# Graph attention on eight cores: one attention moved behind a later tile, narrower sums, a limit on gathers in flight

**Trace summary.** One profiled execution on the slowest core, in us unless ns is written; L12 is line 12 of the kernel. 1 busy time (PEld: TensorE's weight loads), 2 busy tenths in 40 slices (PEclk: granted clock), 3 DMA queues, 4 the chain that ended last, 5 costly groups with the idle time before them and its releaser, 6 DMA issues.

```text
span 285.6 us, 2594 instructions; the slowest of 8 cores (251.0 to 285.6 us)
## 1 busy us (share of the span) xinstructions
PE 138.5 (49%) x575; PEld 83.3 (29%) x575; DVE 157.5 (55%) x734; ACT 117.8 (41%) x185; POOL 112.1 (39%) x121
## 2 busy tenths in 40 slices
PE   0387686495134039900630396498003549505550
PEld 0376475221000016300520252252003545304330
DVE  0699999779404171549600846716683565535731
ACT  2277899997336565720000837351000020071114
POOL 2243224120877437817784000377374874000000
PEclk9999997959655555775555589557755556965595
DMA  6999899995899999999434491021021021001000
GB/s 127 304 325 243 230 333 339 354 303 237 221 280 321 330 334 320 311 334 332 169 46 25 157 367 64 11 46 29 6 53 20 18 45 18 0 0 55 0 2 20
DMA packets 16701, 48.05 MB, mean 168 GB/s; under 512 B 3528, under 2 KB 5206, under 8 KB 16684
## 3 DMA queue, kind: packets, MB, share of 16 engines
q1 hardware_dynamic: 12444, 38.93, 42.5%
q0 software_dynamic: 4096, 8.74, 12.6%
q10 hardware_dynamic: 144, 0.20, 0.3%
HBM read 44.86 MB, written 4.88 MB: 174 GB/s over the span
## 4 chain that ended last, share of the span: by engine, by line
DVE 37%; PE 21%; issue 13%; another core or an unknown queue 11%; DMA 10%; ACT 5%; POOL 1%; ACTq 0%; DVEq 0%; SPq 0%; POOLq 0%
PE po L698 8%; DVE cand L902 5%; DMA table<-H 4%; DVE bn L824 4%; PE keys L646 3%; DMA X<-in_x 3%; DVE rbn L845 3%; PE pt L721 3%; DVE spare L909 3%; PE pt L742 2%; DMA adjbuf<-in_adj 2%; DVE lefts L910 2%; ACT L490 2%; DVE top L910 2%
## 5 line engine op out<-in xcount | busy, mean ns | idle before, releaser
L477 ACT ACTIVATE signs<-adjbuf,neg_tiny 128x1024 bf16<-128x1024 f32 x64 | 69.8, 1141 | 39.6 <-PE keys L646 14.7
L446 POOL DMA_INDIRECT X<-table,idx x50 | 51.2, 1025 | 52.0 <-DVE idx L937 39.3
L646 PE MATMUL keys<-signs,packw 128*128 128x512 bf16 x128 | 47.9, 516 | 19.0 <-ACT signs L477 14.4
L446 POOL DMA_INDIRECT GG<-table,idx x30 | 30.8, 1027 | 28.1 <-DMA table<-H 12.5
L902 DVE MAX8 cand<-keys 128x8 f32<-128x64 f32 x128 | 17.6, 216 | 19.5 <-PE keys L646 14.2
L646 PEld LDWEIGHTS keys<-signs,packw 128*128 128x128 bf16 x128 | 13.4, 121 | 47.0 <-ACT signs L477 24.0
L561 ACT ACTIVATE prob<-lg 128x144 f32<-128x144 f32 (+1 forms) x3 | 0.9, 309 | 55.5 <-DVE lg L1015 37.7
L732 PE MATMUL pt<-vmaxima,back 128*128 128x12 f32 x16 | 3.9, 372 | 33.6 <-DVE vmaxima L981 17.2
L424 POOL TENSOR_SCALAR X<-X,nmean 128x128 f32<-128x128 f32 x14 | 10.5, 756 | 22.4 <-DVE nmean L830 22.4
L709 PE MATMUL pt<-more,ltri 128*128 128x9 bf16 (+1 forms) x3 | 0.6, 187 | 36.3 <-DVE more L949 36.3
L824 DVE BATCH_NORM_STATS2 bn<-X 128x6 f32<-128x128 f32 x64 | 13.2, 275 | 8.6 <-DMA X<-in_x 8.6
(11 more groups left out here) (178 smaller groups left out, 307.4 us busy)
## 6 DMA issues: line engine op xcount, KB each, us to landing
adjbuf<-in_adj SPq DMA_DIRECT2D x64, 512.0 KB
table<-H POOLq DMA_DIRECT2D x8, 532.0 KB, 10.8
X<-in_x SPq DMA_DIRECT2D x8, 512.0 KB, 11.9
X<-table,idx POOLq DMA_INDIRECT x50
GG<-table,idx POOLq DMA_INDIRECT x30
out<-o SPq DMA_DIRECT2D x1, 384.0 KB, 2.8
packw<-in_packw SPq DMA_DIRECT2D x1, 256.0 KB
weights<-in_weights ACTq DMA_DIRECT2D x1, 196.0 KB, 7.8
```

The lines of the kernel that those rows point to most:

```text
L446: nc.gpsimd.indirect_dma_start(buf[:, k, :], None, table, bass.IndirectOffsetOnAxis(ap=index[:, k:k + 1], axis=0), bounds_check=N - 1, oob ...
L477: nc.scalar.activation(signs[:, n % SIGN_RING, :], adjbuf[:, n % ADJ_RING, :], ACT.Sign, bias=neg_tiny[:, :]).then_inc(signed, 1)
L646: last = nc.tensor.matmul(keys[:, t % 2, half * 512:(half + 1) * 512], packw[:, c * BPC + k, :], signs[:, n % SIGN_RING, at:at + 512], sta ...
```

**Old kernel.**

- median of 3 runs: 289.46 us (288.99 to 291.4)
- profiled execution: 287.51 us, span of its slowest core (3) 285.6 us
- spans of cores 0 to 3: 279.0, 284.9, 273.5, 285.6 us
- spans of cores 4 to 7: 251.0, 254.7, 257.6, 253.3 us
- busy on core 3: VectorE 157.5 us, TensorE 138.5 us, ScalarE 117.8 us, GpSimd 112.1 us

**Task.**

```python
h = relu(layernorm(x))
v = logmap0(h)                       # a factor per node
h = (v @ W.T).reshape(n, 4, 32)      # 4 heads
e_l, e_r = einsum(h, a_l), einsum(h, a_r)
logits = leaky_relu(e_l[:, None] + e_r[None, :], 0.2)   # kept where adj + eye > 0
attn = softmax(logits, axis=1)
out = silu(einsum(attn, h) + bias)
x = x + expmap0(out)
```

**Patch.** The attention of group 0 moves by one tile: VectorE does it after the lists of tile 5 and the lanes of group 1, and reduces its sums (`keep_sums`, taken out of `attend`) only after the lists of tile 6. The points in TensorE's and ScalarE's order move with it: the ranks and the tells of a group stand behind chunks 0 and 1 of a tile, the maxima behind chunk 2 and the rest of group 0's attention behind chunk 4 of tile 6. A tile's sums take two 128-column slots of `po` in place of four, so four tiles fit and TensorE waits for a reduction four tiles back. GpSimd waits, before each gather from the third of a list on, until the gather two before it has landed; two semaphores per list count the even and the odd ones. A new list starts without such a wait on the list before it.

```diff
-    LANES_IN, ATTEND_IN = (3, 6, None), (5, None, None)
+    LANES_IN, ATTEND_IN = (3, 6, None), (6, None, None)
+    RANK_IN, TELL_IN, MAXIMA_IN, LARGEST_IN = 0, 1, 2, 4
...
+        def sums_of(t):
+
+            return po[:, t % 4 // 2, t % 2 * 2 * D:(t % 2 + 1) * 2 * D]
...
             def fetch(buf, index, done):
                 for k in range(index.shape[1]):
+
+                    if k >= 2:
+                        pool.wait_ge(done[k % 2], 16 * (k // 2))
                     nc.gpsimd.indirect_dma_start(
                         buf[:, k, :], None, table, bass.IndirectOffsetOnAxis(ap=index[:, k:k + 1], axis=0),
-                        bounds_check=N - 1, oob_is_err=False).then_inc(done, 16)
+                        bounds_check=N - 1, oob_is_err=False).then_inc(done[k % 2], 16)
...
-                if t in ATTEND_IN and c == 3:
+                if t in ATTEND_IN and c == LARGEST_IN:
                     probs(ATTEND_IN.index(t))
...
             def sums(t, j, back_j):
 
-                if t >= 2:
-                    pe.wait_ge(sums_kept, t - 1)
+                if t >= 4:
+                    pe.wait_ge(sums_kept, t - 3)
                 pe.wait_ge(weighted, t + 1)
 
-                for k in range(0, NEAR, 4):
-                    w = min(4, NEAR - k)
-                    nc.tensor.matmul(po[:, t % 2, 0:w * D].rearrange("p (g c) -> p g c", g=w), ident[:, :],
-                                     rows_of(t)[:, k:k + w, 0:D], start=(k == 0), stop=False)
-                nc.tensor.matmul(po[:, t % 2, 2 * D:3 * D], ident[:, :], selfp[:, j, :], start=False, stop=False)
-                nc.tensor.matmul(po[:, t % 2, 3 * D:4 * D], back_j, vsum[:, :], start=False, stop=True) \
-                    .then_inc(summed, 1)
+                to = sums_of(t)
+                for k in range(0, NEAR, 2):
+                    nc.tensor.matmul(to.rearrange("p (g c) -> p g c", g=2), ident[:, :], rows_of(t)[:, k:k + 2, 0:D],
+                                     start=(k == 0), stop=False)
+                nc.tensor.matmul(to[:, 0:D], ident[:, :], selfp[:, j, :], start=False, stop=False)
+                nc.tensor.matmul(to[:, D:2 * D], back_j, vsum[:, :], start=False, stop=True).then_inc(summed, 1)
...
-                if t in LANES_IN and c == 1:
+                if t in LANES_IN and c == RANK_IN:
                     rank(LANES_IN.index(t))
-                if t in LANES_IN and c == 3:
+                if t in LANES_IN and c == TELL_IN:
                     tell(LANES_IN.index(t))
-                if t in ATTEND_IN and c == 1:
+                if t in ATTEND_IN and c == MAXIMA_IN:
                     move_maxima(ATTEND_IN.index(t))
-                if t in ATTEND_IN and c == 3:
+                if t in ATTEND_IN and c == LARGEST_IN:
                     move_largest(ATTEND_IN.index(t))
                     attend(ATTEND_IN.index(t))
...
+
+                dve.wait_ge(summed, t1)
                 for t in range(t0, t1):
-                    dve.wait_ge(summed, t + 1)
-                    V.tensor_reduce(ends[:, t, :], po[:, t % 2, :].rearrange("p (g c) -> p c g", g=4), AX, ALU.add) \
+                    V.tensor_reduce(ends[:, t, :], sums_of(t).rearrange("p (g c) -> p c g", g=2), AX, ALU.add) \
                         .then_inc(sums_kept, 1)
...
                 weigh_rows(g)
-                keep_sums(g)
...
                         decode(t0, t1)
+                if t in ATTEND_IN:
+                    keep_sums(ATTEND_IN.index(t))
                 if t + 1 in LANES_IN:
...
             attend(1)
+            keep_sums(1)
...
             attend(2)
+            keep_sums(2)
```

More of the change, by code:

```diff
@@ L276, in build @@
         lists_ready = sem("lists_ready")
-        gathered = [sem(f"gathered{t}") for t in range(OWN)]
-        v_gathered = [sem(f"v_gathered{g}") for g in range(len(GROUPS))]
+        gathered = [[sem(f"gathered{t}_{k}") for k in range(2)] for t in range(OWN)]
+        v_gathered = [[sem(f"v_gathered{g}_{k}") for k in range(2)] for g in range(len(GROUPS))]
         att_step = sem("att_step")
@@ L465, in _ @@
             for t in range(OWN):
-                pool.wait_ge(gathered[t], 16 * NEAR)
+                for k in range(2):
+                    pool.wait_ge(gathered[t][k], 16 * NEAR // 2)
             for g in range(len(GROUPS)):
-                pool.wait_ge(v_gathered[g], 16 * LANE)
+                for k in range(2):
+                    pool.wait_ge(v_gathered[g][k], 16 * LANE // 2)
         @block.scalar
@@ L971, in lane_logits @@
                 rows = lane_rows(g)
-                dve.wait_ge(v_gathered[g], 16 * LANE)
+                for k in range(2):
+                    dve.wait_ge(v_gathered[g][k], 16 * LANE // 2)
                 att.step(V.tensor_tensor(vlg[:, :, :], rows[:, :, D:ROW], rows[:, :, ROW:HW].broadcast_to([P, LANE, HEADS]),
@@ L992, in near_logits @@
                 for t in range(t0, t1):
-                    dve.wait_ge(gathered[t], 16 * NEAR)
+                    for k in range(2):
+                        dve.wait_ge(gathered[t][k], 16 * NEAR // 2)
                 att.step(V.tensor_tensor(near, rows[:, :, :, D:ROW],
```

**Outcome.** The kernel now needs 1.8% more time.

The changed kernel takes 294.15 us (293.52 to 294.23, three runs) against 289.46 us before: a ratio of 1.0175, 95% interval 1.0109 to 1.024. It is slower by a little under 2%, clear of the noise. The prediction was 268 us and faster.

A forecast was written before the change was run, and what follows sets the result against it. The prediction took the slowest core, on the longer die 0, to end the kernel, with VectorE hanging behind piled-up gathers. It summed 289.5 - 17 - 7 - 2.5 + 5 = 268 us, range 253 to 288 us.

The forecast's parts named there:

- the long wait at the subtraction: Line 1018, core 3 of die 0: VectorE's 17.06 us wait hangs behind piled-up gathers; the whole 17 us comes off.
- other waits charged to an unknown queue: Rest of core 3's waits charged to another core or unknown queue: about half of 14 us, say 7 us, comes off.
- 5 us for slower gathering: GpSimd's gathers under the limit of two: slower, but the first attention also starts later, so 5 us is charged.
- The 88 us: The 34 gathers the first attention needs: some 88 us under the limit in place of 43 us, an estimate.
- one landing time for all gathers: GpSimd's gathers: if one lands within 5.2 us, two on their way allow one every 2.6 us.
- The case named as the strongest on the other side: Adjacency stream: landing about 8 us, 34 gathers 136 us, VectorE waits before every attention, end near 298 us; slower by over 1% 0.16.
- the 2.5 us forecast: Sums over two slots instead of four: halves the eight reductions of 692 ns, about 2.5 us less.

**Why the prediction was wrong.**

**The main cause.** The limit of two gathers on their way removes the stops of one die (stretches in which engines stand with nothing to wait for by the trace), and it holds back the rows of all eight cores; here the second costs more than the first. With the limit alone on the kernel before, the time was 294.91 us against 288.68 us, as much as with the whole change (294.15 us against 289.46 us). With the limit taken out of the change, the die that has no stops ended at 257.9 us in place of 290.7 us: the limit costs about 33 us there. On the die with stops its cost and its gain cannot be parted, but under the limit all eight cores wait 31 to 35 us for the lane rows of the first two groups. The stops that it removes were worth 27.9 us, the distance of the two dies before, and only on one of them.

**Right: the long wait at the subtraction belongs to GpSimd's gathers.** Before, VectorE waited 17.06 us at the subtraction of the list maxima (line 1018) on core 3 with its matmuls long done, and the prediction laid this to the gathers that GpSimd had piled up; under the limit it waits 4.07 us, the time of the matmuls. The prediction took off 17 us for this and 7 us for other waits charged to an unknown queue; the chain after has no such share at all, and the distance of the dies fell from 27.9 us to 0.1 us. That this came from the limit and not from moving the attention shows twice: with the limit alone, the attention left in its place, all eight cores wait 4.07 us at that instruction; with the limit taken out of the change the stops came back (9.71 us there on core 7), and the time was 292.25 us against 288.68 us, no gain. The move was to keep the adjacency stream out of a stop's way; it did not shorten the kernel.

**Wrong: 5 us for slower gathering.** This is the step that failed: the limit's cost was put at 5 us and measured about 33 us. The 88 us that the prediction gave the first 34 gathers, which the first attention needs, were nearly right: they took 94.5 us from the first start to the last (71.49 to 165.97 us on core 7). What was wrong is when they are wanted. The prediction let the first attention start so late that only 5 us were left over. It did not work out that start for a VectorE freed of its stops: VectorE was ready at 142.3 us. With the prediction's own 88 us the last of the 34 would start at 159.5 us, 17 us later. In the run VectorE stood for 26.26 us; before the later attentions it stood for 6.66 and 5.25 us more, 38.2 us in all. The moved attention did not hide the wait.

**Wrong: one landing time for all gathers.** The prediction let every gather land within 5.2 us and so one go every 2.6 us. The 5.2 us was the time from the start of a row's last gather to VectorE going on, in a stretch in which the adjacency stream (the load of the 512 KB chunks) was paused (25 to 46 GB/s by the page of the kernel before, against 311 to 334 GB/s just ahead of it). Under the stream a gather lands in 6.9 us and one goes every 3.9 us; behind it in 2.6 us, one every 1.7 us. That the 34 came near 88 us even so is luck: 20 of them were slower than assumed and 14 faster. The case named as the strongest on the other side, a gather every 4 us and an end near 298 us, is what came in kind: VectorE waits for rows before every attention, and the time is 294 us, though the first 34 gathers took 94.5 us and not the 136 us of that case.

**Where the 33 us arise.** With the limit kept for the first 34 gathers alone, the die without stops ended at 278.4 us; with it kept for the other 58 alone, at 257.3 us, as without any limit (257.9 us). So the limit costs where gathers land late, under the stream. With both parts limited, as in the changed kernel, both dies end at 290.7 to 290.8 us, some 12 us later still. This fits the waits of 6.66 and 5.25 us before the later attentions: GpSimd starts the later gathers late and, limited, does not catch up.

**Small terms.** The reductions fell from 692 to 415 ns, 2.2 us for all eight, near the 2.5 us forecast. Whether this shortens the kernel is not shown: VectorE now waits for the sums of a whole group at once (6.72 and 5.83 us on core 7). The moved attention has no term in the sum, and it cost some 4 us: without limit and without stops the cores end at 257.9 us, where die 1 of the kernel before ended at 254.0 us. VectorE then waits 8 to 10 us for tile 6, whose last chunks TensorE packs only behind the sums of the first attention.

**What to carry to other kernels.**

A limit on transfers in flight sets a rate, at best the number over the landing time (measured here: one gather every 3.9 us at 6.9 us, every 1.7 us at 2.6 us); take the landing time in the stretch where the limit will act, and compare the rate with the moment at which the first consumer will be ready once the old wait is gone. Limit only the stretch that needs it: here 58 of the 92 gathers under the limit gave 267.21 us against 288.27 us, all 92 gave a loss (294.15 us against 289.46 us). Where one die is longer than the other, read a core of each: what is gained on the long one has to be set against what the same edit costs on all.

**What was not expected of the hardware.**

Rows of gathers on GpSimd with no wait between them went along with stops of other engines on one die of the chip, and the limit of two gathers took the stops away (the dies 27.9 us apart before, 0.1 us after). The other die runs the same program without them, so a clash of two engines inside a core does not explain them by itself. The engine that stops is not always VectorE. With four gathers allowed on their way in place of two, TensorE on core 7 got one matmul every 1.5 to 2.9 us, with nothing to wait for by the trace, while core 1 ran six in 1.46 us. With the limit on the first 34 gathers alone, VectorE stood for 38.26 us on core 3 and 39.44 us on core 1, and for only 7.73 and 7.16 us at the same instruction on cores 0 and 2. Nor does every such row cost as much: with the first 34 gathers sent without a limit and the others with it, the dies ended 6 us apart. On one chip it was die 0, on another die 1, the same for every kernel with such stops that ran there.

A large number on the way is not needed: with at most four within a list the dies ended 18.5 us apart. Whether it is the number, or the lack of pauses between gathers, was not separated. Nor is it known what the engines lack in these stops. The Trainium skill, Runtime: NRT & Kernel Launch, section "Instruction fetch mechanics", says that each sequencer fetches its next instructions by a DMA queue of its own, mostly hidden. A slow fetch would fit engines that go one instruction at a time with no wait, but no run here shows it. One trace speaks against a late arrival: in the stop of 38.26 us on core 3 one packet of the instruction queues moved near its start (between 171 and 172 us) and none between 172 and 221 us, while VectorE went on at 208.79 us.
